# Maxima split by VectorE and only transposed by TensorE, experts' weights loaded later, and a new table of durations

### What does this kernel compute?

```python
x = x + L0_attn(layernorm(x))            # q, k = exp(-0.5 * (h @ W + b)**2); out = (sum(q * k) * v) @ Wo + bo
...
h = layernorm(x, ln1_scale, ln1_shift)
scores = einsum('bqhd,bkhd->bhqk', h @ wq, h @ wk)       # 16 heads of 8
attn = softmax(where(causal, scores, -inf) / sqrt(8))
x1 = x + (attn @ (h @ wv)) @ wo + bo
h = layernorm(x1, ln2_scale, ln2_shift)
p = softmax of the two largest of h @ gate_w             # 8 experts
x2 = x1 + sum_e p[e] * ((silu(h @ w1[e]) * (h @ w2[e])) @ w3[e])     # 128 -> 256 -> 128
```

### What does the change do?

Five things change together.

- The maxima of a context are split by VectorE into a rounded head and the exact rest, in one buffer `spread`. TensorE then makes one transposition for each tile of 128 queries. Before, ScalarE wrote the full value twice and the negated rounded value into a second buffer `relief`, and TensorE added a 4-byte matmul against the identity and one in the rounded format. The buffers `relief` and `identr` are gone.
- The loads of the experts' weights `w1`, `w2` and `w3` become units of their own on SyncE's queue: `w1` behind the rows of all keys, `w2` behind the rows of the first maxima, `w3` before the second part of the residual is moved. Before, all three followed the parameters.
- The two memsets of the blind rows move from GpSimd to VectorE.
- Many durations in the scheduler's table are new.
- `EASE` goes from 0.1 to 0 and `CHUNK_FIRST` from 1 to 3.

```diff
-FILL_FIRST, CHUNK_FIRST = 18.0, 1.0
-EASE = 0.1
+FILL_FIRST, CHUNK_FIRST = 18.0, 3.0
+EASE = 0.0
...
-    pool("blind", 0, 1.5)
-    pool("ones", 0, 1.1)
+    pool("ones", 0, 0.8)
     pool("zero_queries", 0, 1.75)
-    dve("zero_queries", 1, 4.0)
+    dve("zero_queries", 1, 3.2)
+    dve("blind", 0, 1.2)
...
-        pe("turn", c, 0.3, ("x_normal", c), *if_(c, ("turned", c - 1)))
+        pe("turn", c, 0.22, ("x_normal", c), *if_(c, ("turned", c - 1)))
...
-        pe("q_spread", c, 0.6, ("k_rests", c), ...)
+        pe("q_spread", c, 0.9, ("k_rests", c), ...)
...
-        act("q_place", c, 0.5 * PLACED_BY_ACT[c], ...)
+        act("q_place", c, 0.62 * PLACED_BY_ACT[c], ...)
...
+    for n in range(2):
+        sp("w_loaded", n, 2.8, 0.4, ("k_rows", NC - 1), *if_(n == 1, ("max_placed", 0)))
     for n in range(EXPERTS):
-        act("w_heads", n, 0.55, ("x_loaded", NC - 1), *if_(n == 0, ("v_out", NC - 1)))
+        act("w_heads", n, 0.55, ("w_loaded", n % 2), *if_(n == 0, ("v_out", NC - 1)))
...
+        if h == 1:
+            sp("down_loaded", 0, 0.45, 5.0, ("residual_moved", 0), ("max_placed", NG - 1))
...
-        act("max_spread", c, 0.35, ("maximum", LAST_MAX[c]), *if_(c >= 2, ("turn_max", c - 2)))
-        pe("turn_max", c, 0.4, ("max_spread", c), *if_(c == 0, ("q_place", NC - 1)))
-        act("max_rows", c, 0.35, ("turn_max", c), *if_(c >= 2, ("max_placed", c - 2)))
+        dve("max_spread", c, 0.25, ("maximum", LAST_MAX[c]), *if_(c >= 2, ("turn_max", c - 2)))
+        pe("turn_max", c, 0.17, ("max_spread", c), *if_(c == 0, ("q_place", NC - 1)))
+        act("max_rows", c, 0.28, ("turn_max", c), *if_(c >= 2, ("max_placed", c - 2)))
...
-        pool("unseen", n, 0.8, ("exponential", LAST_OF_TILE[m, s]))
+        pool("unseen", n, 0.4, ("exponential", LAST_OF_TILE[m, s]))
...
-        pe("context", m, 0.3 + HG * sum(w / 2250 for w in widths), ("exponential", LAST_EXP[m]),
+        pe("context", m, 0.1 + HG * sum(w / 2250 for w in widths), ("exponential", LAST_EXP[m]),
...
-        pe("gate", h, 0.2, ("z_turned", h))
+        pe("gate", h, 0.36, ("z_turned", h))
...
-    act("silu_table", 0, 1.5, ("exponential", len(EXPS) - 1), ("up_copy", EARLY_UPS - 1))
+    act("silu_table", 0, 2.2, ("exponential", len(EXPS) - 1), ("up_copy", EARLY_UPS - 1))
...
-        pe("down", m, 0.9, ...)
+        pe("down", m, 0.82, ...)
...
-                        sp.wait_ge(sem("mix_params_loaded"), 16)
-                        sp.wait_ge(sem("later_params_loaded"), 16)
-                        for n, w in enumerate((w1, w2)):
-                            sp.dma_start(w_s[n][:, :, :], w).then_inc(w_in[n], 16)
-                        sp.dma_start(w3_s[:, :, :, :], w3).then_inc(sem("down_loaded"), 16)
+                def w_loaded(n):
+                    sp.dma_start(w_s[n][:, :, :], (w1, w2)[n]).then_inc(w_in[n], 16)
+
+                def down_loaded(_):
+                    sp.dma_start(w3_s[:, :, :, :], w3).then_inc(sem("down_loaded"), 16)
...
-                def blind(_):
-                    g_.memset(blind_queries, MASKED).then_inc(sem("blind_made"), 1)
-                    g_.memset(blind_keys, 0.0).then_inc(sem("blind_made"), 1)
...
-                    g_.tensor_copy(identr[:, :].bitcast(F32R), ident[:, :])
...
-                for some in spread + relief:
+                for some in spread:
...
+                def blind(_):
+                    v.memset(blind_queries, MASKED).then_inc(sem("blind_made"), 1)
+                    v.memset(blind_keys, 0.0).then_inc(sem("blind_made"), 1)
...
+                def max_spread(c):
+
+                    g, h = CONTEXTS[c]
+                    parted = sem("max_parted")
+                    dve.wait_ge(sem("maximum"), LAST_MAX[c] + 1)
+                    if c >= 2:
+                        dve.wait_ge(sem("turn_max"), c - 1)
+                    else:
+                        dve.wait_ge(sem("spread_cleared"), c + 1)
+                    places = spread[c % 2][:, :, :].rearrange("p t (i x) -> p t i x", i=HG)
+                    head, rest = places[:, :, :, 0], places[:, :, :, SHARE]
+                    own_max = rowmax[:, g, :, tiles_of(h)].rearrange("p i t -> p t i")
+                    v.tensor_copy(head.bitcast(F32R), own_max).then_inc(parted, 1)
+                    dve.wait_ge(parted, c + 1)
+                    v.tensor_tensor(rest, own_max, head, ALU.subtract).then_inc(sem("max_spread"), 1)
...
-                def max_spread(c):
-                    g, h = CONTEXTS[c]
-                    act.wait_ge(sem("maximum"), LAST_MAX[c] + 1)
...
-                    a.copy(places(spread)[:, :, :, 0:SHARE + 1:SHARE], own_max.to_broadcast([P, TH, HG, 2]))
-                    a.mul(places(relief)[:, :, :, SHARE:SHARE + 1].bitcast(F32R), own_max, -1.0).then_inc(sem("max_spread"), 1)
...
                 def turn_max(c):
                     pe.wait_ge(sem("max_spread"), c + 1)
-                    if c == 0:
-                        pe.wait_ge(sem("ones"), 1)
                     misc_free(("turn_max", c))
                     for t in range(TH):
-                        to = misc[0:MAX_ROWS, t * P:(t + 1) * P]
-                        t_.matmul(to, spread[c % 2][:, t, 0:MAX_ROWS], ident[:, :], start=t == 0, stop=False)
-                        last = t_.matmul(to, relief[c % 2][:, t, 0:MAX_ROWS].bitcast(F32R), identr[:, :].bitcast(F32R),
-                                         start=False, stop=t == TH - 1)
+                        last = t_.transpose(misc[0:MAX_ROWS, t * P:(t + 1) * P], spread[c % 2][:, t, 0:MAX_ROWS], ident[:, :])
                     last.then_inc(sem("turn_max"), 1)
```

More of the change, by code:

```diff
@@ L180, in work_order @@
         dve("x1_normal", c, 0.52, ("x1_root", c), *if_(c >= 2, ("turn1", c - 2)))
-        pe("turn1", c, 0.3, ("x1_normal", c), *if_(c, ("turned1", c - 1)))
+        pe("turn1", c, 0.22, ("x1_normal", c), *if_(c, ("turned1", c - 1)))
         act("turned1", c, 0.46, ("turn1", c), *if_(c >= 2, ("v", c - 2)))
-        pe("k", c, 0.68, ("turned1", c), *if_(c, ("k_rests", c - 1)))
+        pe("k", c, 0.7, ("turned1", c), *if_(c, ("k_rests", c - 1)))
         pe("v", c, 0.45, ("turned1", c), ("k", c), ("v_out", c - 1) if c else ("values_out", NC - 1))
-        pe("q_spread", c, 0.6, ("k_rests", c), ("signs", 0), *if_(c, ("q_place", c - 1)), *if_(0 < c <= 2, ("q_place_v", c - 1)))
+        pe("q_spread", c, 0.9, ("k_rests", c), ("signs", 0), *if_(c, ("q_place", c - 1)), *if_(0 < c <= 2, ("q_place_v", c - 1)))
         if c == 0:
             act("signs", c, 1.2, ("values_out", 0))
-        act("q_place", c, 0.5 * PLACED_BY_ACT[c], ("q_spread", c), ("zero_queries", 0), ("zero_queries", 1))
+        act("q_place", c, 0.62 * PLACED_BY_ACT[c], ("q_spread", c), ("zero_queries", 0), ("zero_queries", 1))
         if PLACED_BY_ACT[c] < HG:
-            dve("q_place_v", c, 0.6 * (HG - PLACED_BY_ACT[c]), ("q_spread", c), ("zero_queries", 0), ("zero_queries", 1))
+            dve("q_place_v", c, 0.68 * (HG - PLACED_BY_ACT[c]), ("q_spread", c), ("zero_queries", 0), ("zero_queries", 1))
         act("k_heads", c, 0.4, ("k", c))
@@ L203, in work_order @@
         for s in range(3):
-            pool("residual", 3 * h + s, 1.2, ("x1_deviation", h))
+            pool("residual", 3 * h + s, 1.11, ("x1_deviation", h))
+        if h == 1:
+            sp("down_loaded", 0, 0.45, 5.0, ("residual_moved", 0), ("max_placed", NG - 1))
         sp("residual_moved", h, 1.8, 2.3, ("residual", 3 * h + 2), ("max_placed", NG - 1))
@@ L233, in work_order @@
         act("context_out", c, 0.27, ("context", LAST_PAIR[c]), *if_(c >= 2, ("turn_context", c - 2)))
-        pe("turn_context", c, 0.25, ("context_out", c))
+        pe("turn_context", c, 0.15, ("context_out", c))
         dve("reciprocals", c, 0.12, ("turn_context", c))
@@ L237, in work_order @@
     for h in range(2):
-        pe("turn_att", h, 0.25, ("attended", NG * h + NG - 1), *if_(h == 1, ("exponential", len(EXPS) - 1)))
+        pe("turn_att", h, 0.15, ("attended", NG * h + NG - 1), *if_(h == 1, ("exponential", len(EXPS) - 1)))
         act("att_turned", h, 0.27, ("turn_att", h))
-        pe("project", h, 0.5, ("att_turned", h))
+        pe("project", h, 0.4, ("att_turned", h))
         dve("z", h, 0.36, ("project", h), ("residual_moved", h), ("residual_moved", 1))
-        pool("out_begun", h, 0.7, ("z", h))
+        pool("out_begun", h, 0.75, ("z", h))
         dve("z_stats", h, 0.41, ("z", h))
@@ L275, in work_order @@
         h, e = divmod(m, EXPERTS)
-        pe("down", m, 0.9, ("hidden", KH * m + 1) if h == 0 else ("hidden_late", KH * m + 1),
+        pe("down", m, 0.82, ("hidden", KH * m + 1) if h == 0 else ("hidden_late", KH * m + 1),
            ("gating", 3 * h + 2), *if_(m >= EXPERTS + 2, ("combine", m - 2)),
@@ L454, in build_program @@
         spread = [sb(f"spread{i}", [P, TH, MAX_ROWS + SHARE]) for i in range(2)]
-        relief = [sb(f"relief{i}", [P, TH, MAX_ROWS + SHARE]) for i in range(2)]
```

(11 more changed lines are left out.)

### What did one profiled run look like?

One profiled execution on the slowest core, in us unless ns is written; L12 is line 12 of the kernel. 1 busy time (PEld: TensorE's weight loads), 2 busy tenths in 40 slices (PEclk: granted clock), 3 DMA queues, 4 the chain that ended last, 5 costly groups with the idle time before them and its releaser, 6 DMA issues.

```text
span 157.6 us, 3585 instructions; the slowest of 8 cores (155.0 to 157.6 us)
## 1 busy us (share of the span) xinstructions
PE 147.8 (94%) x1155; PEld 106.8 (68%) x1155; DVE 114.4 (73%) x417; ACT 97.9 (62%) x224; POOL 63.9 (41%) x115
## 2 busy tenths in 40 slices
PE   7998996699999999999999999999999997999992
PEld 2366886595655556566665576557767996999992
DVE  6798979849969889999589869923223378975572
ACT  6847764449876665567666667687865756422320
POOL 7796211299963548530023114325126367200000
PEclk9999999779999999999999999999999999999999
DMA  3675998121200003100000000000000000010001
GB/s 90 149 291 184 239 324 284 61 73 62 69 21 2 8 27 86 33 8 4 10 0 0 8 7 0 0 12 0 2 4 0 2 4 0 0 37 0 0 2 33
DMA packets 5260, 8.42 MB, mean 53 GB/s; under 512 B 618, under 2 KB 4458, under 8 KB 4858
## 3 DMA queue, kind: packets, MB, share of 16 engines
q1 hardware_dynamic: 5098, 7.87, 16.1%
q10 hardware_dynamic: 144, 0.33, 0.8%
HBM read 4.99 MB, written 0.26 MB: 33 GB/s over the span
## 4 chain that ended last, share of the span: by engine, by line
PE 79%; POOL 5%; issue 5%; DVE 4%; DMA 3%; ACT 3%; DVEq 0%; POOLq 0%
PE ps L1381 14%; PE ps L1257 14%; PE ps L1299 13%; PE ps L1319 11%; PE ps L1403 9%; PE ps L1282 3%; DMA xs<-x 3%; PE ps L1209 3%; POOL rs L620 2%; PE ps L1283 2%; PE ps L1143 1%; PE ps L1220 1%; ACT qop L1000 1%; PE ps L1329 1%; PE ps L1180 1%
## 5 line engine op out<-in xcount | busy, mean ns | idle before, releaser
L1078 ACT ACTIVATE probs<-ps 128x512 f32<-128x512 f32 (+1 forms) x80 | 41.5, 555 | 13.1 <-PE ps L1299 12.4
L819 DVE CUSTOM_DVE_ANT_0 unread<-ps,hidden_s 128x512 bf16<-128x512 f32 (+1 forms) x64 | 36.5, 619 | 6.6 <-PE ps L1257 6.3
L1257 PE MATMUL ps<-kop,qop 128*128 128x512 f32 (+1 forms) x96 | 33.6, 400 | 1.8 <-ACT qop L1000 1.4
L1299 PE MATMUL ps<-qop,kop 128*128 128x512 f32 (+1 forms) x80 | 29.8, 403 | 0.3 <-ACT probs L1078 0.2
L675 POOL TENSOR_SCALAR_AFFINE_SELECT probs<-probs 64x256 f32<-64x256 f32 x32 | 12.9, 411 | 36.9 <-ACT probs L1078 36.4
L1257 PEld LDWEIGHTS ps<-kop,qop 128*128 128x128 f32 x96 | 17.2, 192 | 8.9 <-DVE rowmax L819 4.1
L819 DVE CUSTOM_DVE_ANT_0 unread<-ps,hidden_s,first_max 128x256 bf16<-128x256 f32 (+1 forms) x32 | 18.8, 613 | 4.1 <-PE ps L1257 3.8
L1319 PE MATMUL ps<-probs,vop 128*9 128x256 f32 (+3 forms) x384 | 20.1, 327 | 0.0
L1381 PE MATMUL ps<-h_head,w_head 128*128 128x256 f32 x64 | 19.6, 306 | 0.2 <-DVE shared L937 0.2
L1299 PEld LDWEIGHTS ps<-qop,kop 128*128 128x128 f32 x80 | 14.3, 188 | 5.8 <-ACT probs L1078 3.2
L1381 PE MATMUL ps<-h_head,w_rest 128*128 128x256 f32 x64 | 18.0, 282 | 0.0
(11 more groups left out here) (136 smaller groups left out, 246.9 us busy)
## 6 DMA issues: line engine op xcount, KB each, us to landing
w_s<-w SPq DMA_DIRECT2D x3, 1024.0 KB, 10.6
kop<-parts SPq DMA_DIRECT2D x12, 128.0 KB, 2.6
hidden_s<-later_params SPq DMA_DIRECT2D x1, 964.5 KB, 6.9
xs<-x SPq DMA_DIRECT2D x4, 128.0 KB, 4.3
kop<-probs SPq DMA_DIRECT2D x1, 512.0 KB, 7.7
mix_s<-mix_params ACTq DMA_DIRECT2D x1, 323.5 KB, 4.3
qop<-maxrows SPq DMA_DIRECT2D x8, 32.0 KB
yo<-shared SPq DMA_DIRECT2D x4, 64.0 KB, 2.3
```

The costliest lines, as they stand in the source:

```text
L819: v.tensor_tensor_reduce(out=unread[n % 2][:, 0:end - at], in0=max_b[n % MAX_BANKS][:, 0:end - at], in1=hidden[:, SEQ - W * (t + 1) + at:S ...
L1078: a.activation(probs_of(m)[:, i:i + n, at:at + w], exp_b[e % EXP_BANKS][:, 0:n * w].rearrange("p (i q) -> p i q", i=n), ACT.Exp, scale=SCALE)\
L1257: t_.matmul(max_b[n % MAX_BANKS][:, 0:end - at], queries_of(g, i, slice(t * P, (t + 1) * P)), keys_of(g, i, slice(at, end)), start=True, s ...
L1299: t_.matmul(to, kop[:, g, (j + s) * P:(j + s + 1) * P].bitcast(F32R), qop[:, g, i:i + n, h * HALF + first:(h + 1) * HALF].bitcast(F32R), s ...
```

### What were the times without the change?

| | before |
|---|---|
| time, median of 3 runs | 159.71 us (157.96 to 160.47) |
| profiled execution, its own time | 159.34 us |
| span of its slowest core | 157.6 us (cores: 155.0 to 157.6) |
| TensorE busy | 147.8 us, 94% |
| VectorE busy | 114.4 us, 73% |
| ScalarE busy | 97.9 us, 62% |
| GpSimd busy | 63.9 us, 41% |
| chain that ended last, by engine | TensorE 79%, GpSimd 5%, issue 5%, VectorE 4%, DMA 3%, ScalarE 3% |

### What happened to the run time?

The edit cost 2.0% of the run time.

The changed kernel takes 162.31 us (median of 4 runs, 161.62 to 162.46) against 159.28 us for the kernel before: ratio 1.020, 95% interval 1.0156 to 1.0245. Medians and ranges are of all executions; the ratios leave out those in which the cores of one half of the chip ran longer at a lower clock. The kernel is slower, by about 2%, where 155.2 us were forecast with a range up to 159.8 us. The profiled execution took 162.46 us; its slowest core spans 160.7 us.

A forecast was written before the change was run, and what follows sets the result against it. Small steps and their waits bound the kernel until about 40 us, then TensorE; 5.8 + 1.2 - 2.0 - 0.5 = 4.5 us less than 159.7 gives 155.2 us, range 151.8 to 159.8 us.

The forecast's parts named there:

- TensorE is freed of 0.73 us in each of 8 turns, 5.8 us: Turning of the maxima: one turn falls from 1.03 us to an estimated 0.30 us on TensorE, 5.8 us less over 8 turns.
- VectorE's two operations cost 0.45 us per turn, 3.6 us, of which 2 us are lost: Two small operations per turn on VectorE, priced by ScalarE's 218 ns copy plus a wait; maxima come later, 2 us taken back.
- The memsets of the blind rows leave the chain, 1.2 us gained: GpSimd's two memsets, 1.42 + 1.03 us on the chain of waits, go between VectorE's own steps; half counted, 1.2 us gained.
- Orders and later weights cost 0.5 us: New orders of the units and later loads of the experts' weights, counted together at plus 0.5 us.
- The way to the other side: At 42 to 55 us, slow weight loads cause two stalls of about 4 us, giving 163 us; slower by over 2%: 0.11.

### Why the prediction missed

**The main cause.** The change slowed the kernel because it gave VectorE two small operations per context, a rounding and a subtraction of 8 values per partition, that read and write SBUF and, in this kernel, often had to wait for GpSimd's tensor operations under way. On the slowest core the sixteen took 7.5 us instead of the 2.9 us that they take when the two groups of GpSimd's operations beside them (the rests of the weights, the residual) are cut to one column. VectorE's program has the reductions of the next scores behind them, so these came late, and TensorE waited for row maxima 4.2 us in all instead of 1.0 us. Behind the last of these waits came a further stretch with a mean granted clock of 0.77. With GpSimd's two groups cut to one column, and VectorE's work kept, the kernel took 156.8 us instead of 162.3; with the two operations moved to ScalarE it took 156.9. Each of the two undoes the whole loss and brings the kernel under the 159.3 to 159.7 us of before.

The Trainium skill, page "SBUF — State Buffer", section "Who interferes with whom", says that a VectorE instruction with two SBUF inputs contends with a GpSimd instruction that reads SBUF, that a copy can contend as well, and that the loser is blocked fully and not slowed. That agrees: the copy beside GpSimd's operation took 1.19 us and the subtraction 0.96 us, each up to the end of GpSimd's, beside 0.14 and 0.18 us at best. By the same section of the Trainium skill ScalarE never waits for another engine there. The trace agrees: its two operations kept to a mean of 205 and 221 ns with GpSimd as busy. By that section of the Trainium skill, too, the one that issues first holds what they share for its whole instruction. Here the measurement decides: with VectorE's two operations and TensorE's plain transpositions put alone into the kernel before, one subtraction lasted 5.92 us, past the ends of seven of GpSimd's instructions in a row.

**TensorE is freed of 0.73 us in each of 8 turns, 5.8 us.** Right. A turn of a context's maxima fell from 1.03 to 0.23 us, 0.80 us less. Put alone into the kernel before, with ScalarE doing the spreading and the rests left out, it brought the time from 159.36 to 155.75 us (3.6 us, or 4.4 us by the ratio of 0.973), and the median span of cores at full clock from 155.3 to 150.7 us.

**VectorE's two operations cost 0.45 us per turn, 3.6 us, of which 2 us are lost.** This step failed. The price was taken from ScalarE's copy of 16 values per partition, 218 ns, and ScalarE's operations, at 205 and 221 ns beside a busy GpSimd, don't wait for GpSimd's. On VectorE they took 7.5 us on the slowest core (5.0 to 7.5 us over the cores), and the loss in time was 162.31 - 156.93 = 5.4 us, not 2. About 2 us of this are there on cores without a low-clock stretch too: at a clock of 0.997 or more they span 155.1 to 155.8 us in the changed kernel and 152.8 to 154.2 us with the two operations on ScalarE. That this is the forecast 2 us is luck, as the price behind it was half of the true one and the part that was to be lost had no reason given. The busy share, 17.60 of 20 us, also misled: it told that VectorE had room on average, and the loss came from single operations of over 1 us ahead of others in VectorE's program, with only three score banks between it and TensorE. The trace of before had the warning, on its slowest core:

```profile
7.09 0.58 DVE L746 TENSOR_SCALAR shared<-xs,st,rs 128x128 f32<-128x128 f32 x2
...
7.75 1.39 DVE L746 TENSOR_SCALAR shared<-xs,st,rs 128x128 f32<-128x128 f32 x2
```

```profile
7.52 1.47 POOL L604 MEMSET probs<- 1x1536 f32 x1
```

Two of VectorE's normalisations took 0.58 us, and the next two 1.39 us, beside GpSimd's memset of 7.52 to 8.99 us.

**The memsets of the blind rows leave the chain, 1.2 us gained.** Wrong. The chain is the series of operations that ended last, each released by the one before. VectorE issued the memsets ahead of the first statistics, so that these started at 6.71 us instead of 4.94 and TensorE's first transposition at 9.33 instead of 7.82 us. On GpSimd again they gave 161.42 us against 162.31, not resolved, and with the two small operations on ScalarE 156.97 against 156.93 us, nothing. The term is about zero: the chain was rid of the memsets at 7.57 us and had them back at 4.37 us.

**Orders and later weights cost 0.5 us.** Too small. With the two small operations on ScalarE, the kernel with all of the rest of the change took 156.93 us and the one with none of it 155.75; their ratios to before, 0.983 and 0.973, have intervals that just overlap, so the times alone do not settle it. The cores at full clock show more: a median of 153.0 against 150.7 us, and 153.1 us with the memsets back on GpSimd. So the new orders, durations and later loads cost about 2 us. Which of them does, no run separates.

**The way to the other side: two stalls of 4 us for the weights, 163 us.** The time nearly met it, the mechanism not. ScalarE waited for the weights once, 2.9 us, and a load landed in a median of 6.3 us. The first rows of maxima, behind the first load in the queue, were issued at 47.47 us and stood on the chain for 4.12 us. With loads and order as they are and the two small operations on ScalarE, the kernel took 156.9 us.

**The clock.** The prediction had no term for it. On the cores of the changed kernel each stretch at the lower level goes with about 2 us: they span 155.1 us with none, 157.3 and 157.4 us with one, 159.2 and 159.3 us with two, 159.7 to 160.7 us with three. But of the three on the slowest core only the third, behind the gap at 65 to 70 us, belongs to VectorE's two operations. The other two (clock 0.66 at 10 to 15 us, 0.69 at 35 to 40 us) began before the first of these operations, and with them on ScalarE the slowest core had the same two and spanned 155.2 us. A low-clock stretch later than 40 us came on seven of the eight cores of the changed kernel, and on none with the two operations on ScalarE or with GpSimd's two groups cut, in the profiled executions. The 5.5 us between the slowest cores, 160.7 and 155.2 us, are about 3.2 us of waits for row maxima and about 2 us of clock. Why some gaps bring such a stretch and others do not, and why cores of one run differ in it, stays open.

### What carries over to other kernels?

Before small work is moved to VectorE, look which engines' operations run beside it: a VectorE operation that reads and writes only SBUF can last as long as what GpSimd is doing, whatever its own size, and a price from ScalarE's rows doesn't show that. Where such an operation stands in order ahead of work that TensorE waits for, give it to ScalarE, or keep GpSimd's long or gapless series out of that stretch. And a short wait of a nearly full TensorE may cost its length and a stretch at the lower clock on top: compare cores that had the same low-clock stretches, which tells the two apart.

### What did the hardware show that was not expected?

- With VectorE's two operations alone put into the kernel before, a VectorE subtraction of 128x8 lasted 5.92 us beside nine of GpSimd's tensor operations without a gap; it started 0.15 us after the first and got through only as the last began, at 44.80 us. In the changed kernel the same subtraction, also inside a series without a gap, was through at 56.65 us, as the first of GpSimd's five operations ended. What decides it was not tested. The rows of the changed kernel, VectorE's and then GpSimd's, on core 2:

```profile
55.93 0.72 DVE L839 TENSOR_TENSOR spread<-rowmax,spread 128x8 f32<-128x8 f32 x1
```

```profile
55.87 3.52 POOL L638 TENSOR_TENSOR w_rest<-w_s,w_head 128x256 fp32r<-128x256 f32 x5
```

- Cores of one and the same run of the same program spanned 155.1 us with no stretch at the lower clock and 160.7 us with three. Not all of that is clock: TensorE's waits for row maxima were 2.8 us on the one and 4.2 us on the other.
